# Reordering a fused attention and expert kernel: masked q a group ahead, V's projections apart, a second output bank, the first group's setup elsewhere

## What was changed

In STEADY and SECOND the four masks of q are made at the end of the group before (`p`) instead of among the maxima. V's two projections are a step of their own after q's; they use banks 1 and 3, for the second group the bank of the transposes, and stand there between the steps of the gate. The eighth output of a group, and from the second group on the sixth, go to the transposes' bank. E is split in keys and maxima, with the gate's hidden layer between them for its third sequence. In the first group the weight splits and the first half of the gate table stand before the second pair's maxima, the rest of the table right after them.

```diff
 START: ...
-         a("pair_exp", 1), a("E", 1), a("pair_t", 1), a("pair_max", 1), a("self_sub"), a("X", 2), a("X", 3),
-         *[a("pair_heads", J + jj) for jj in range(J)], a("AV", 0), a("E", 2), a("self_w"), a("X", 4), a("weights"),
-         a("split_w", 0), a("split_w", 1), a("AV", 1), a("fin", 0), a("rec", 0), a("rec", 1), a("X", 5),
+         a("split_w", 0), a("split_w", 1), a("pair_exp", 1), a("weights"), a("E", 1), a("pair_t", 1), a("pair_max", 1),
+         a("weights_sum"), a("self_sub"), a("X", 2), a("X", 3),
+         *[a("pair_heads", J + jj) for jj in range(J)], a("AV", 0), a("E", 2), a("self_w"), a("X", 4),
+         a("AV", 1), a("fin", 0), a("rec", 0), a("rec", 1), a("X", 5),
 SECOND: ...
-     10.75: [a("S", 2)], 11: [f("hid", 0), f("logit", 0), a("M", 4), f("soft", 0), a("M", 5), f("mix2"), a("S", 3)],
-     12: [a("M", 6)], 12.5: [a("M", 7)], 13.5: [a("mexp")], 12.75: [f("high_w", 4)], 14: [f("split3"), f("split_w", 4)], 14.5: [a("mt")], 15: heads(a, "m_heads"),
-     15.5: [a("self_sub")], 16.5: [a("self_w")], 17: [a("E", 0), a("X", 0)], 17.5: [a("X", 1)],
+     11: [f("hid", 0), a("proj_v", 0), f("logit", 0), a("S", 2), f("soft", 0), a("proj_v", 1), f("mix2"), a("M", 4)],
+     12.5: [a("M", 5)], 12.75: [f("high_w", 4)], 14: [a("S", 3), f("split3"), a("M", 6), f("split_w", 4)], 14.5: [a("M", 7)],
+     15: [a("mexp")], 15.5: [a("mt")], 16: [*heads(a, "m_heads"), a("self_sub")],
+     16.75: [a("self_w")], 17: [a("E", 0), a("X", 0)], 17.5: [a("X", 1)],
...
-     27.5: [p("lora2"), p("split_s")], 28: [p("split_x")], 28.5: [p("proj")], 30: [p("self")],
+     27.5: [p("lora2"), p("split_s")], 28: [p("split_x")], 28.5: [p("proj"), p("proj_v", 0), p("proj_v", 1)],
+     29.5: [p("q_heads", 0)], 30: [p("self"), p("q_heads", 1)], 30.5: [p("q_heads", 2)], 31: [p("q_heads", 3)],
 STEADY: ...
-    {0: [f("split2"), a("M", 1)], 0.5: [a("S", 1), a("M", 2)], 1: [a("M", 3)], 1.5: [l("hid", 1), a("q_heads", 0)],
-     2: [a("S", 2), l("logit", 1), a("M", 4), l("soft", 1)], 2.5: [a("M", 5), a("q_heads", 1)],
+    {0: [f("split2"), a("M", 1)], 0.5: [a("S", 1), a("M", 2)], 1: [a("M", 3)], 1.5: [l("hid", 1), a("S", 2), a("M", 4)],
+     2: [l("logit", 1), a("M", 5), l("soft", 1)],
...
-     6.5: [a("mt"), l("mix3", 3)], 7: [a("q_heads", 2), a("q_heads", 3), a("m_heads", 0), a("m_heads", 1)],
+     6.5: [a("mt"), l("mix3", 3)], 7: [a("m_heads", 0), a("m_heads", 1)],
...
-     11: [a("E", 2), f("hid", 0), a("X", 4), f("logit", 0), a("X", 5), f("soft", 0), a("AV", 0), f("mix2"),
+     11: [a("E_keys", 2), f("hid", 0), a("E_max", 2), a("X", 4), f("logit", 0), a("X", 5), f("soft", 0), a("AV", 0), f("mix2"),
...
-     21.5: [p("lora2")], 22: [p("split_s")], 22.5: [p("split_x")], 24.5: [p("proj")], 27: [p("self")],
+     21.5: [p("lora2")], 22: [p("split_s")], 22.5: [p("split_x")], 24.5: [p("proj"), p("proj_v", 0), p("proj_v", 1)],
+     27: [p("self")], 28: [p("q_heads", 0)], 28.5: [p("q_heads", 1)], 29: [p("q_heads", 2)], 29.5: [p("q_heads", 3)],

+        def value_bank(i, keys_too):
+            if i == 1:
+                return bank_v
+            return bank_a[3 if keys_too else 1]
+        def out_bank(j, o):
+            spare = j < groups - 1 and (o == 7 or (o == 5 and j > 0))
+            return bank_v if spare else bank_o

 TensorE:
-                for bank, w in ((0, 1), (1, 2), (2, 0)):
+                for bank, w in ((0, 1), (2, 0)):
...
-                wait(pe, act_proj, 5 * i + 3)
+            def proj_v(i, keys_too):
+                bank = value_bank(i, keys_too)
+                if not keys_too:
+                    hi_passes(bank, w_hi[:, 2], w_lo[:, 2], flat(s2_hi))
+                    lo_pass(bank, w_hi[:, 2], flat(s2_lo)).then_inc(pe_proj, 1)
+                    return
+                wait(pe, act_proj, 5 * i + (4 if i == 1 else 1))
                 for b in range(NB):
...
             def E(i, b):
+                E_keys(i, b)
+                E_max(i, b)
```

More of the change, by code:

```diff
@@ L117 @@
 START = [a("load"), a("consts"), a("load_s"), a("lora1"), a("stage"), a("natural"), a("split_s"),
-         a("lora2"), a("split_x"), a("biases"), a("proj"), a("self"), p("load"), *heads(a, "first_q"),
+         a("lora2"), a("split_x"), a("biases"), a("proj"), a("proj_v", 0), a("proj_v", 1), a("self"), p("load"),
+         *heads(a, "first_q"),
          *[a("half", k) for k in range(4)], a("M", 0), a("half", 4), a("M", 1), a("half", 5), a("high_w", 0), a("high_w", 1),
@@ L568, in self_w @@
                 wait(pool, act_ps, i + 1)
-                wait(pool, act_proj, 5 * i + 3)
+                wait(pool, act_proj, 5 * i + 4)
                 nc.gpsimd.tensor_tensor(v_self[:], v_self[:], kf[:], ALU.mult).then_inc(pool_pv, 1)
@@ L644, in proj @@
                 wait(pe, dve_s2_lo, i + 1)
-                for bank, w in ((0, 1), (1, 2), (2, 0)):
+                for bank, w in ((0, 1), (2, 0)):
                     hi_passes(bank_a[bank][:], w_hi[:, w], w_lo[:, w], flat(s2_hi))
                     lo_pass(bank_a[bank][:], w_hi[:, w], flat(s2_lo)).then_inc(pe_proj, 1)
-                wait(pe, act_proj, 5 * i + 3)
+            def proj_v(i, keys_too):
[5 more added lines that the diff above has]
+                wait(pe, act_proj, 5 * i + (4 if i == 1 else 1))
                 for b in range(NB):
-                    last = nc.tensor.matmul(bank_a[1][:, b * P:b * P + P], x1[:, b], wraw[:, 2],
-                                            start=True, stop=True)
+                    last = nc.tensor.matmul(bank[:, b * P:b * P + P], x1[:, b], wraw[:, 2], start=True, stop=True)
                 last.then_inc(pe_proj, 1)
@@ L661, in S @@
                     wait(pe, act_self, i + 1)
-                    wait(pe, act_proj, 5 * i + 5)
+                    wait(pe, act_proj, 5 * i + (3 if i == 1 else 5))
                 else:
@@ L705, in E, with E_keys @@
             def E(i, b):
+                E_keys(i, b)
+                E_max(i, b)
+            def E_keys(i, b):
                 if b == 0 and i == 0:
@@ L716, in E, with E_max @@
                     nc.tensor.matmul(bank_a[g], keys[rows, b], q_heads[rows, :, b, :], start=True, stop=False)
+            def E_max(i, b):
                 if b == 0 and i == 0:
@@ L789, in f2 @@
                 _, kind, e = OUTS[o]
-                bank = bank_o
-                if c == 0 and o != SUMMED + 1:
+                bank = out_bank(j, o)
+                if c == 0 and o == 0:
+                    wait(pe, act_out, copies(j, 0) - 1)
+                elif c == 0 and o == 6 and out_bank(j, 5) is bank_v:
+                    wait(pe, act_out, copies(j, 5))
+                elif c == 0 and o == 7 and bank is bank_v:
+                    wait(pe, act_out, copies(j, 6))
+                    wait(pe, dve_fin, 12 * (j + 2))
+                elif c == 0 and o == 5 and bank is bank_v:
+                    wait(pe, dve_fin, 12 * (j + 2))
+                elif c == 0 and o != SUMMED + 1:
                     wait(pe, act_out, copies(j, o))
@@ L863, in logit @@
                                  start=True, stop=True).then_inc(pe_logit, 1)
-            run({"biases": biases, "lora1": lora1, "lora2": lora2, "proj": proj, "self": self_, "S": S, "half": half, "mt": mt_, "pair_t": pair_t, "E": E,
+            run({"biases": biases, "lora1": lora1, "lora2": lora2, "proj": proj, "proj_v": proj_v, "self": self_, "S": S, "half": half, "mt": mt_, "pair_t": pair_t, "E": E, "E_keys": E_keys, "E_max": E_max,
                  "AV": AV, "wo": wo, "f1": f1, "f2": f2, "hid": hid_, "tok_h": tok_h, "tok_o": tok_o,
@@ L912, in proj, with proj_v @@
                 wait(act, pe_proj, 5 * i + 3)
-                nc.scalar.activation(flat(v_self), bank_a[1][:], ACT.Copy).then_inc(act_proj, 1)
-                wait(act, pe_proj, 5 * i + 4)
                 nc.scalar.activation(flat(q), bank_a[2][:], ACT.Identity, bias=bias[:, 0:1]).then_inc(act_proj, 1)
-                wait(act, pe_proj, 5 * i + 5)
-                wait(act, pool_vpad, NB * i)
-                nc.scalar.activation(flat(v_sb), bank_a[1][:], ACT.Copy).then_inc(act_proj, 1)
+            def proj_v(i, keys_too):
+                wait(act, pe_proj, 5 * i + 4 + keys_too)
+                if keys_too:
+                    wait(act, pool_vpad, NB * i)
+                dst = v_sb if keys_too else v_self
+                nc.scalar.activation(flat(dst), value_bank(i, keys_too), ACT.Copy).then_inc(act_proj, 1)
             def self_(i, _):
@@ L1002, in f2 @@
                     wait(act, mixed3, 4 * j - 3)
-                nc.scalar.activation(outs[:, TILE[o]].rearrange("p b t -> p (b t)"), bank_o,
+                nc.scalar.activation(outs[:, TILE[o]].rearrange("p b t -> p (b t)"), out_bank(j, o),
                                      ACT.Copy).then_inc(act_out, 1)
@@ L1023, in split3 @@
                 high(x2_hi[:], x3[:]).then_inc(act_x3, 1)
```

(9 more changed lines are left out.)

## What the kernel has to compute

```python
x = x + lora(x, language)                 # rank 16, one adapter per sequence, and an embedding
# 16 heads of width 8; keys and values: 128 of x (masked by a length) and the token's own of s
q = (s + b_self) @ Wq + bq
k, v = [x + b_prev, s + b_self] @ Wk + bk, [x, s] @ Wv + bv
x = x + softmax([q @ k_prev, q . k_self]) @ v @ Wo + bo
# two layers of experts, 128 -> 512 -> 128 with relu; the gate is taken from token 0 of each sequence
x = x + eo*g[0] + s0*g[1] + s1*g[2]       # layer 2: one chosen expert, two shared
x = x + (a*wa + b*wb)*g[0] + s0*g[1] + s1*g[2] + s2*g[3]   # layer 3: two chosen, three shared
```

## Where the time went without the edit

| what | before |
|---|---|
| median of 3 runs | 689.05 us (688.49 to 689.94) |
| profiled execution | 688.71 us, span 686.9 us, mean granted clock 0.975 |
| TensorE / VectorE / ScalarE / GpSimd busy | 639.9 / 411.0 / 337.1 / 134.1 us |
| one steady group (207.7 to 286.5 us) | 78.80 us, TensorE busy 77.34 |
| from 22 to 59 us (first group's attention) | TensorE busy 20.88 of 37.00, clock 0.73 |
| last attended values of the first group end on TensorE | 49.75 us |
| one mask of q on VectorE in a steady group | 0.48 us, and 1.57 us at 244.98 us |
| outputs' copy before the next expert (o = 5, o = 7) | TensorE's next matmul about 0.15 us late each |

### One profiled run, no edit

How to read it: one execution, slowest core, us unless ns; L and a number is a source line. 1 busy time by engine, 2 the same in 40 slices (tenths; PEclk the granted TensorE clock), 3 DMA queues, 4 the chain that set the end, 5 groups by cost and what they waited for, 6 DMA issues and landing times.

```text
span 686.9 us, 12378 instructions
## 1 busy us (share of the span) xinstructions
PE 639.9 (93%) x4618; PEld 471.9 (69%) x4618; DVE 411.0 (60%) x832; ACT 337.1 (49%) x542; POOL 134.1 (20%) x197
## 2 busy tenths in 40 slices
PE   4865979999999999999999999999999999999997
PEld 3333748567687766876687675877677675979795
DVE  4756771777476575567576575666666574642425
ACT  2552617543745456362744447363654537444443
POOL 1111101014300160012400260011600152005000
PEclk9877989999999999999999999999999999999999
DMA  7004405103143040702225030611326030423100
GB/s 263 0 19 162 159 0 185 62 16 115 41 144 118 10 144 18 230 14 83 72 97 166 1 125 30 205 57 37 118 64 198 1 124 16 158 89 124 54 25 15
DMA packets 20002, 61.15 MB, mean 89 GB/s; under 512 B 3236, under 2 KB 3688, under 8 KB 19944
## 3 DMA queue, kind: packets, MB, share of 16 engines
q1 hardware_dynamic: 19224, 60.05, 27.1%
q10 hardware_dynamic: 720, 0.32, 0.2%
HBM read 58.26 MB, written 2.10 MB: 88 GB/s over the span
## 4 chain that ended last, share of the span: by engine, by line
PE 83%; DVE 12%; issue 2%; ACT 2%; DMA 1%; POOL 0%; ACTq 0%; DVEq 0%
PE banks L601 13%; PE banks L782 13%; PE banks L806 11%; PE banks L606 11%; PE banks L602 11%; PE banks L716 5%; PE banks L667 4%; PE banks L740 4%; DVE m_nat L1179 3%; PE banks L828 2%; DVE q_heads L1170 2%; PE banks L747 1%; PE banks L723 1%; PE banks L650 1%; PE banks L656 1%
## 5 line engine op out<-in xcount | busy, mean ns | idle before, releaser
L1232 DVE SCALAR_TENSOR_TENSOR h_lo<-banks,h_hi 128x512 fp32r<-128x512 f32 x160 | 110.4, 690 | 137.2 <-ACT h_hi L989 136.3
L989 ACT ACTIVATE h_hi<-banks 128x512 fp32r<-128x512 f32 x160 | 95.4, 596 | 116.3 <-PE banks L606 112.4
L782 PEld LDWEIGHTS banks<-x,ring 128*128 128x128 f32 x768 | 94.6, 194 | 16.2 <-issue 7.0
L782 PE MATMUL banks<-x,ring 128*128 128x128 f32 x768 | 105.0, 282 | 0.8 <-DVE x L1320 0.8
L806 PE MATMUL banks<-h_ex,ring 128*128 128x128 f32 x768 | 103.8, 278 | 0.0
L806 PEld LDWEIGHTS banks<-h_ex,ring 128*128 128x128 f32 x768 | 95.1, 193 | 4.7 <-ACT h_ex L986 1.9
L1179 DVE TENSOR_REDUCE m_nat<-banks 128x8 f32<-128x1024 f32 x64 | 76.6, 1216 | 12.8 <-PE banks L667 9.0
L986 ACT ACTIVATE h_ex<-banks,wab_g 128x512 f32<-128x512 f32 x64 | 44.0, 688 | 80.2 <-PE banks L782 80.1
L931 ACT ACTIVATE probs<-banks 128x1024 f32<-128x1024 f32 x64 | 63.8, 1024 | 29.4 <-PE banks L723 29.3
L601 PE MATMUL banks<-x_hi,sh_hi 128*128 128x512 f32 (+1 forms) x168 | 74.3, 442 | 0.0
L601 PE MATMUL banks<-h_hi,sh_hi 128*128 128x512 f32 x160 | 71.5, 447 | 0.1
(11 more groups left out here) (170 smaller groups left out, 909.2 us busy)
## 6 DMA issues: line engine op xcount, KB each, us to landing
ring<-experts SPq DMA_DIRECT2D x96, 512.0 KB, 4.1
x<-xT SPq DMA_DIRECT2D x8, 256.0 KB, 2.9
s<-sT SPq DMA_DIRECT2D x8, 256.0 KB, 4.1
out<-x SPq DMA_DIRECT2D x7, 256.0 KB, 2.1
ring<-shared SPq DMA_DIRECT2D x3, 512.0 KB, 5.9
outs<-shared SPq DMA_DIRECT2D x2, 512.0 KB, 7.9
const<-consts ACTq DMA_DIRECT2D x1, 257.5 KB, 3.7
wraw<-wqkvo SPq DMA_DIRECT2D x1, 256.0 KB
```

The costliest lines, as they stand in the source:

```text
L782: last = nc.tensor.matmul(bank[:, cc * P:cc * P + P], ring[:, n % RING, cc * P:cc * P + P], src, start=True, stop=True)
L989: nc.scalar.activation(dst, bank_h[u % 2], ACT.Relu).then_inc(act_unit, 1)
L1232: nc.vector.scalar_tensor_tensor(h_lo[:, u % 2], bank_h[u % 2], 0.0, h_hi[:, u % 2].bitcast(F32), ALU.max, ALU.subtract).then_inc(dve_lo, 1)
```

## Timing with the edit

The kernel now needs 2.4% less time.

The changed kernel takes 672.49 us, median of 4 runs (671.85 to 673.62), against 689.5 us before on the same chip (688.49 to 690.09). The ratio is 0.976, 95% interval 0.9748 to 0.9771. The profiled executions stand at spans of 686.9 and 670.1 us, 16.8 us apart.

The account below looks back on a forecast made before the run. TensorE bounds the steady groups, busy 77.34 of 78.80 us. About 1.9 us a group (11 in six), 4 at the start and 4.5 in the second group sum to 19.5, to 669.5; with 1 us kept, 670.5, 8 in 10 between 663 and 679.

Parts of the forecast that it names:

- The start: First group: moving gate table and weight splits into VectorE's free time shortens the output projection's 9.3 us wait by 4 us.
- Masked q: Steady groups: masks moved to where VectorE has gaps and GpSimd is still; TensorE's wait for q, about 0.57 us, goes.
- The maxima: Steady groups: maxima lose a neighbour, the masks, that stretched to 1.57 us beside GpSimd; about 0.60 us a group.
- The gate's wait: Steady groups: E's keys fill TensorE's wait for the gate, about 0.26 us a group.
- Banks: Steady groups: two output banks and V's own bank close three gaps of about 0.15 us.
- The second group: V's matmuls fill the gate's stretch; 3.35 us wait and half-speed matmuls go, about 6, less 1.5 for shorter cover: 4.5 net.
- the 1 us kept in reserve: Whole kernel: 1 us kept for new waits, taking the forecast from 669.5 to 670.5 us.
- The way to a slower kernel: Moved masks run at 1.57 us, delaying split-offs TensorE needs: about 4 us a group lost, near 693; slower 0.04.

## Afterwards

### Why the prediction held in its sum, and which of its terms missed

The forecast was 670.5 us, between 663 and 679; 672.49 was measured, against 689.5 before. The main cause is what was argued: work was taken out of the ways on which TensorE waits, most of it VectorE's. The stages show it: the first group's wait for its output projection fell from 9.25 to 5.33 us, the second group is 2.4 us shorter, and a steady group takes 77.38 instead of 78.81 us; the third stage to the end together gave 8.7 us. The terms were less good than the sum.

- **The start, 4 us.** Right in cause and size. The last finish (VectorE's work on the attended values) had stood behind gate table and weight splits; with these moved into VectorE's idle time, the wait shrank by 3.9 us, and with the old order put back alone it was 9.26 us again and the kernel took 677.21 us. The first stage gave 5.72 us in the trace. The 1.8 beyond the 3.9 are earlier attended values, which no term had; the move is not shown to cause them, as the same stage took between 53.3 and 54.9 us in this kernel and the five others with the same program there.
- **Masked q, 0.57 us a group.** The mechanism was right, the size too small. With the masks back among the maxima a group took 0.82 us more and TensorE waited 0.9 us for them. A mask takes 0.48 us alone and up to 1.60 us beside GpSimd's gated sums; at the end of the group before, the longest takes 0.63 us, and TensorE's weight loads wait 1.3 us a group for the split-offs of h, as before.
- **The maxima, 0.60 us a group.** The gain came, but its stated reason was wrong. The prediction said that the maxima lose a slow neighbour, the masks. With the masks back the wait did not return; with only the third sequence's scores back behind the next unit it did, 0.6 us, and a group took 78.17 us, 0.79 more. These scores had come too late on TensorE, and the gate's small steps stood ahead of their maxima on VectorE.
- **The gate's wait, 0.26 us a group.** This step failed. It said that E's keys fill TensorE's wait for the gate's hidden layer (E is the step that forms the scores again for the exponentials, from keys and maxima). The wait was filled, by E's four matmuls of maxima; but the hidden layer's matmuls now stand between E's keys and its maxima, so E ends later, its exponentials start 0.98 us later, and the next E waits 0.71 us for them. E whole again made a group 0.65 us shorter (76.73 us) and the kernel 668.62 us. About 0.9 of the forecast's 1.9 us a group was thus lost: 0.26 that was no gain, and 0.65 paid.
- **Banks, about 0.45 us a group for three gaps of 0.15.** Mis-sized. With one output bank a group took 0.56 us more; those are two of the gaps, so each is worth almost twice what was read from the starts of the matmuls. V's own bank was not tried alone.
- **The second group, 4.5 us net.** 2.4 came. The 3.35 us wait and the half-speed stretch behind it went as forecast, worth about 6; the new waits were charged with 1.5 and measure 3.1 us. Of these 1.73 is the wait for the copied maxima, and 1.1 of that is one weight split on VectorE between the last two maxima: with the split moved behind them the wait was 0.60 and the stage 1.24 us shorter, although the total stayed at 672.71 us. The half microsecond between 6 less 3.1 and the measured 2.4 is not accounted for.

The steady terms, each undone alone, add up only roughly: 0.82 for the masks, 0.79 for the scores' place and 0.56 for the banks make 2.17, less 0.65 for the split of E 1.52; the group is 1.43 us shorter. They need not add, as they share one chain, and so V's bank cannot be read off from the rest.

That the total came within 2 us is in part luck. The six stages from the third to the eighth gave 8.0 us where 11 were forecast, and the second group 2.1 us too little; against that stand 1.7 us more at the start and 0.7 in the last stage, which no term of the forecast had, and the 1 us kept in reserve.

The way to a slower kernel, masks as slow in their new place as in the old, did not come about: in a steady group GpSimd has no instruction there (none from 215.95 to 226.99 us). The Trainium skill, SBUF — State Buffer, section "Who interferes with whom", says that a `tensor_scalar` of VectorE can run in a mode that uses the port pair it shares with GpSimd, and that whichever engine comes second waits. The traces agree in part: a mask took 0.48 us without a neighbour and up to 1.60 beside GpSimd's instructions of 1.0 to 1.3 us, while the maxima took 1.21 to 1.23 us beside the same instructions. Which engine came first they do not settle: a mask of 1.57 us starts at 244.98 us and GpSimd's instruction at 245.00.

### What to carry to other kernels

A small wait on the engine that bounds the kernel may be filled with half of an operation only if the other half is not the start of the next chain: here filling 0.26 us cost 0.65 net. Look for the engine that is late at the end of a chain and had idle time earlier in it, as VectorE here in the first group; that move was forecast to a tenth. And weigh each moved step by its own run: gains of 0.8, 0.8 and 0.6 us a group and a loss of 0.65, each measured alone, stood behind a change of 1.43.

### What the runs showed of the hardware that was not expected

TensorE's clock makes stages differ where nothing was altered. The first stage ended between 53.28 and 54.88 us in six kernels with the same program there. In the longest, the kernel with one output bank, the granted clock was 0.53 from 28 to 35 us, in the shortest, the changed kernel, 0.76; from the start of the first scores to the last attended values the two took 27.06 and 25.65 us. Not all of it is the clock: those first scores started anywhere between 22.31 and 23.23 us. In the kernel with one output bank, one steady group was 1.6 us longer than its neighbours; busy time in three stretches of 2 us of it (columns: TensorE, its weight loads, VectorE, ScalarE, GpSimd, granted clock, DMA share, GB/s):

```profile
490.00:492.00 2.00, 1.96 (x40) 1.41 (x39) 0.51 (x3) 1.32 (x2) 0.00 (x0) 1.00 0.00 0
492.00:494.00 2.00, 1.32 (x12) 0.82 (x12) 1.14 (x7) 0.72 (x2) 0.00 (x0) 0.66 0.00 0
494.00:496.00 2.00, 2.00 (x28) 0.86 (x28) 2.00 (x9) 0.77 (x1) 0.00 (x0) 0.50 0.02 4
```

and TensorE's timeline there:

```profile
490.88 1.08 PE L769 MATMUL banks<-probs,vpad 128*32 128x128 f32 x32
492.68 2.09 PE L743 MATMUL banks<-q_heads,keys 32*128 32x512 f32 x8 [0.71 <-ACT probs L972]
```

The clock fell to half, from 2.4 to 1.2 GHz, at the 0.71 us wait of the fourth E, the wait that the split of E had made, and the eight matmuls took 2.09 instead of 1.14 us. In the other steady groups of the same run the wait stood too and the clock did not fall. The kernel with the third sequence's scores in their old place had two such stages, 71.78 and 79.75 us: there too the fourth E waited 0.71 to 0.72 us, and its eight matmuls took 1.92 and 2.09 us. In the six profiled executions with E split this wait stood in six stages each, and the clock fell in 3 of the 36. In the two kernels with E whole, the kernel before among them, the wait was not there and the granted clock stayed at 1.00 in all twelve such stages, too few to call the wait the cause. So the same short wait sometimes went with a further 1.6 us, and medians of kernels that differ by 1 or 2 us are better compared stage by stage.
